# Low-rank feed-forward stage: chunks in pairs of row and column tiles, three samples in flight, output bias on GpSimd

### What is the reference?

```python
def _layernorm(x, axis=-1, eps=1e-05):
    m = jnp.mean(x, axis=axis, keepdims=True)
    v = jnp.var(x, axis=axis, keepdims=True)
    return (x - m) / jnp.sqrt(v + eps)

def _L3_ffn_ref(x, U1, V1, b1, U2, V2, b2):   # U1 256x64, V1 64x1024, U2 1024x64, V2 64x256
    P = jnp.einsum('bsd,dr->bsr', x, U1)
    H = jax.nn.gelu(jnp.einsum('bsr,rf->bsf', P, V1) + b1)
    Q = jnp.einsum('bsf,fr->bsr', H, U2)
    return jnp.einsum('bsr,rd->bsd', Q, V2) + b2

h = h + _L3_ffn_ref(_layernorm(h, axis=-1), L3_ffn_U1, ..., L3_ffn_b2)   # the last line: returned
```

### What was edited?

The stage is written anew. `u1` and `v2` are laid out twice side by side on the host and `v1` in pairs of chunks, so that `p` stands in both halves of the partitions. Two chunks of the way up go to the two halves of the rows of the array, two of the way back to the two halves of its columns; the product with `v2` adds the two halves of `q` up. The products with the row of ones are gone: GpSimd adds the bias to the stream ahead of time. The first two output tiles share one PSUM bank. Normalized samples and transposed tiles have two buffers, VectorE normalizes three samples ahead, and the order on TensorE is way up of sample n, output of n-1, transposes of n+2, first product of n+1, way back of n. The loops are written out, and a sample is stored with two transfers instead of three. Removed lines stand in the listing above and are left out here, but for the host's.

```diff
@@ -3039,128 +3039,212 @@
 def stage_low_rank(core, tag, u1_d, v1_d, b1_d, u2_d, v2_d, b2_d, out):
...
+    nc, psum, ident, h = core.nc, core.psum, core.ident, core.h
     R, F = 64, 1024
     CH = F // P
+    MISC_BANK, G_BANK, Q_BANK, Y_BANK = 0, 2, 6, 7
+    SIDES = [slice(x * R, (x + 1) * R) for x in range(2)]
     with ExitStack() as ctx:
         sb = lambda name, shape, dt=F32: ctx.enter_context(nc.sbuf_tensor(f"{tag}_{name}", shape, dt))
         sem = lambda name: core.semaphore(f"{tag}_{name}")
...
+        u1, v1, b1 = sb("u1", [P, DK, 2 * R]), sb("v1", [P, CH // 2, P]), sb("b1", [P, CH])
+        u2, v2, b2 = sb("u2", [P, CH, R]), sb("v2", [P, D]), sb("b2", [P, D])
+        xn = sb("xn", [P, 2, NT, D])
+        x_t = sb("x_t", [P, 2, DK, PAD])
+        p_t = sb("p_t", [P, SEQ])
         g_t = sb("g_t", [P, CH, SEQ])
...
+        q_t = sb("q_t", [P, SEQ])
         norm = Norm(core, ctx, tag)
         weights_loaded = sem("weights_loaded")
...
+        b2_added = sem("b2_added")
+        misc_filled = sem("misc_filled")
+        misc_drained = {who: sem(f"misc_drained_{who}") for who in ("act", "dve")}
+        g_filled, g_ready = sem("g_filled"), sem("g_ready")
+        q_filled, q_copied = sem("q_filled"), sem("q_copied")
+        y_filled, y_added = sem("y_filled"), sem("y_added")
         stored = sem("stored")
...
+        weights = [(u1[:, :, :], u1_d), (v1[:, :, :], v1_d), (b1[:, :], b1_d), (u2[:, :, :], u2_d), (v2[:, :], v2_d),
+                   (b2[:, :], b2_d.broadcast_to([P, D]))]
+        OWNER = {"xt": "act", "p": "dve", "y": "dve"}
+        FIRST = [("xt", 0, 0), ("xt", 1, 0), ("xt", 0, 1), ("xt", 1, 1), ("p", 0, 0)]
+        def beside(n):
+            items = [("y", 0, n - 1), ("xt", 0, n + 2), ("xt", 1, n + 2), ("p", 0, n + 1)]
+            return [x for x in items if 0 <= x[2] < NS]
+        bank = Bank([(item, OWNER[item[0]]) for items in [FIRST] + [beside(n) for n in range(NS + 1)] for item in items], 2)
+        def until_misc(engine, item):
+            engine.wait_ge(misc_drained[bank.who[item]], bank.count[item])
+        def misc_ready(engine, item):
+            engine.wait_ge(misc_filled, bank.filled(item))
+        def place(item):
+            return MISC_BANK + bank.slot(item)
         with nc.Block() as block:
             @block.sync
             def _(sp):
                 for dst, src in weights:
                     sp.dma_start(dst, src).then_inc(weights_loaded, 16)
...
+                for n in range(NS):
+                    sp.wait_ge(y_added, 2 * (n + 1))
+                    sp.dma_start(out[n, 0:2 * P, :].rearrange("(t p) d -> p t d", p=P), h[:, n, 0:2, :]).then_inc(stored, 16)
+                    sp.dma_start(out[n, 2 * P:SEQ, :], h[0:ROWS[2], n, 2, :]).then_inc(stored, 16)
+                sp.wait_ge(stored, 16 * 2 * NS)
             @block.gpsimd
             def _(pool):
...
+                for n in range(NS):
+                    norm.pool_rstd(pool, n)
+                    if n == 0:
+                        pool.wait_ge(weights_loaded, 16 * len(weights))
+                    pool.wait_ge(norm.xn_ready, NT * (n + 1))
+                    nc.gpsimd.tensor_tensor(h[:, n, 0:2, :], h[:, n, 0:2, :],
+                                            b2[:, :].unsqueeze(1).broadcast_to([P, 2, D]), ALU.add)
+                    nc.gpsimd.tensor_tensor(h[0:ROWS[2], n, 2, :], h[0:ROWS[2], n, 2, :], b2[0:ROWS[2], :],
+                                            ALU.add).then_inc(b2_added, 1)
             @block.tensor
             def _(pe):
...
+                def fill_beside(item):
+                    kind, j, n = item
+                    before = bank.previous(item)
+                    if before is not None:
+                        until_misc(pe, before)
+                    if kind == "xt":
+                        if j == 0:
+                            pe.wait_ge(norm.xn_ready, NT * (n + 1))
+                        for t in range(NT):
+                            last = nc.tensor.transpose(psum[:, place(item), t * P:(t + 1) * P],
+                                                       xn[:, n % 2, t, j * P:(j + 1) * P], ident[:, :])
+                    elif kind == "p":
+                        until_misc(pe, ("xt", 1, n))
+                        for k in range(DK):
+                            last = nc.tensor.matmul(psum[:, place(item), 0:SEQ], u1[:, k, :], x_t[:, n % 2, k, 0:SEQ],
+                                                    start=(k == 0), stop=(k == DK - 1))
+                    else:
+                        last = nc.tensor.matmul(psum[0:ROWS[2], place(item), 0:D], q_t[:, 2 * P:SEQ], v2[:, :],
+                                                start=True, stop=True)
+                    last.then_inc(misc_filled, 1)
+                def way_up(n, j):
+                    pair = CH // 2 * n + j
+                    if pair >= 2:
+                        pe.wait_ge(g_ready, 2 * (pair - 1))
+                    for x, rows in enumerate(SIDES):
+                        last = nc.tensor.matmul(psum[:, G_BANK + 2 * (pair % 2) + x, 0:SEQ], v1[rows, j, :], p_t[rows, :],
+                                                start=True, stop=True)
+                    last.then_inc(g_filled, 1)
+                def way_back(n):
+                    if n:
+                        pe.wait_ge(q_copied, n)
+                    for j in range(CH // 2):
+                        pe.wait_ge(g_ready, CH * n + 2 * j + 2)
+                        for x, columns in enumerate(SIDES):
+                            last = nc.tensor.matmul(psum[columns, Q_BANK, 0:SEQ], u2[:, 2 * j + x, :], g_t[:, 2 * j + x, :],
+                                                    start=(j == 0), stop=(j == CH // 2 - 1))
+                    last.then_inc(q_filled, 1)
+                def output(n):
+                    pe.wait_ge(q_copied, n + 1)
+                    if n:
+                        pe.wait_ge(y_added, 2 * n - 1)
+                    for t in range(2):
+                        last = nc.tensor.matmul(psum[:, Y_BANK, t * D:(t + 1) * D], q_t[:, t * P:(t + 1) * P], v2[:, :],
+                                                start=True, stop=True)
+                    last.then_inc(y_filled, 1)
+                for item in FIRST[:-1]:
+                    fill_beside(item)
                 pe.wait_ge(weights_loaded, 16 * len(weights))
...
+                fill_beside(FIRST[-1])
+                for n in range(NS + 1):
+                    if n < NS:
+                        until_misc(pe, ("p", 0, n))
+                        for j in range(CH // 2):
+                            way_up(n, j)
+                    if n:
+                        output(n - 1)
+                    for item in beside(n):
+                        fill_beside(item)
+                    if n < NS:
+                        way_back(n)
             @block.scalar
             def _(act):
...
                 nc.scalar.preload_act_table(ACT.Gelu_apprx_tanh)
...
+                def copy_x(item):
+                    if item[0] == "xt":
+                        _, k, n = item
+                        misc_ready(act, item)
+                        nc.scalar.activation(x_t[:, n % 2, k, :], psum[:, place(item), 0:PAD],
+                                             ACT.Copy).then_inc(misc_drained["act"], 1)
+                for item in FIRST:
+                    copy_x(item)
                 act.wait_ge(weights_loaded, 16 * len(weights))
...
+                for n in range(NS):
                     for c in range(CH):
...
+                        pair = CH // 2 * n + c // 2
+                        act.wait_ge(g_filled, pair + 1)
+                        nc.scalar.activation(g_t[:, c, :], psum[:, G_BANK + 2 * (pair % 2) + c % 2, 0:SEQ],
+                                             ACT.Gelu_apprx_tanh, bias=b1[:, c:c + 1]).then_inc(g_ready, 1)
+                    for item in beside(n):
+                        copy_x(item)
             @block.vector
             def _(dve):
...
+                def copy_p(n):
+                    item = ("p", 0, n)
+                    misc_ready(dve, item)
+                    nc.vector.tensor_copy(p_t[:, :], psum[:, place(item), 0:SEQ]).then_inc(misc_drained["dve"], 1)
+                def copy_q(n):
+                    dve.wait_ge(q_filled, n + 1)
+                    nc.vector.tensor_copy(q_t[:, :], psum[:, Q_BANK, 0:SEQ]).then_inc(q_copied, 1)
+                def add(n):
+                    dve.wait_ge(b2_added, n + 1)
+                    dve.wait_ge(y_filled, n + 1)
+                    stream = h[:, n, 0:2, :]
+                    nc.vector.tensor_tensor(stream, psum[:, Y_BANK, :].rearrange("p (t d) -> p t d", t=2), stream,
+                                            ALU.add).then_inc(y_added, 1)
+                    item = ("y", 0, n)
+                    misc_ready(dve, item)
+                    stream = h[0:ROWS[2], n, 2, :]
```

(56 more changed lines are left out.)

### Where does the old version spend its time?

How to read it: one execution, slowest core, us unless ns; L and a number is a source line. 1 busy time by engine, 2 the same in 40 slices (tenths; PEclk the granted TensorE clock), 3 DMA queues, 4 the chain that set the end, 5 groups by cost and what they waited for, 6 DMA issues and landing times. The chain is left out here.

```text
span 3487.2 us, 48765 instructions
## 1 busy us (share of the span) xinstructions
PE 3005.2 (86%) x15206; PEld 1838.7 (53%) x15207; DVE 1681.0 (48%) x5191; ACT 1342.0 (38%) x3505; POOL 340.4 (10%) x366
## 2 busy tenths in 40 slices
PE   4879988889985999977888457998999969999799
PEld 2535555545553666655565334665777734444344
DVE  2646666666664222227777664442111146667411
ACT  0124444444442233326777223222222236566321
POOL 0000000010001000022110011220000032120000
PEclk9679999999997999988999779999999979899766
DMA  8069000000002411110000001401010010000000
GB/s 145 12 205 303 1 9 9 9 9 1 9 9 89 164 33 33 33 57 19 17 9 1 4 15 58 167 31 52 32 33 32 30 47 17 9 17 1 11 13 16
DMA packets 117451, 153.38 MB, mean 44 GB/s; under 512 B 12728, under 2 KB 102221, under 8 KB 116781
## 3 DMA queue, kind: packets, MB, share of 16 engines
q1 hardware_dynamic: 76957, 94.65, 8.3%
q10 hardware_dynamic: 31120, 34.85, 3.9%
q0 software_dynamic: 9216, 21.84, 2.0%
HBM read 80.04 MB, written 71.26 MB: 43 GB/s over the span
## 5 line engine op out<-in xcount | busy, mean ns | idle before, releaser
L838 ACT ACTIVATE a_s<-a_s,a_neg_max 128x333 f32<-128x333 f32 x384 | 216.7, 565 | 376.0 <-DVE a_neg_max L878 376.0
L2864 ACT ACTIVATE a_e<-psum_banks 128x999 f32<-128x999 f32 x256 | 252.4, 1003 | 124.8 <-PE psum_banks L2794 122.2
L2029 PE MATMUL psum_banks<-f_w_up,f2b_x_t 128*128 x784 | 242.3, 462 | 0.7 <-ACT f2b_x_t L2049 0.6
L878 DVE CUSTOM_DVE_ANT_0 a_s<-psum_banks,a_bias 128x333 f32<-128x333 f32 x384 | 178.1, 501 | 78.0 <-PE psum_banks L751 70.2
L1284 ACT ACTIVATE a_s<-a_s,a_neg_max 128x205 f32<-128x205 f32 (+2 forms) x384 | 192.8, 507 | 23.0 <-DVE a_neg_max L1323 23.0
L2908 DVE TENSOR_REDUCE a_den<-a_e 128x4 f32<-128x1332 f32 x96 | 147.0, 1536 | 94.8 <-ACT a_e L2864 94.6
L2073 ACT ACTIVATE f0b_hid_t<-psum_banks,f0b_b_up 128x128 f32<-128x128 f32 x392 | 106.7, 383 | 208.6 <-PE psum_banks L2017 208.6
L2029 PEld LDWEIGHTS psum_banks<-f_w_up,f2b_x_t 128*128 128x128 f32 x784 | 146.2, 192 | 74.9 <-issue 3.0
L2042 PE MATMUL psum_banks<-f_w_down,f0b_hid_t 128*128 x784 | 180.1, 383 | 2.8 <-ACT f0b_hid_t L2073 2.7
L2029 PE MATMUL psum_banks<-f_w_up,f0b_x_t 128*128 x392 | 178.2, 598 | 0.7 <-ACT f0b_x_t L2049 0.7
L762 PE MATMUL psum_banks<-ident,a_s 128*128 128x128 f32 (+1 forms) x1152 | 161.1, 276 | 16.0 <-ACT a_p_t L830 14.4
(11 more groups left out here) (391 smaller groups left out, 5394.9 us busy)
## 6 DMA issues: line engine op xcount, KB each, us to landing
x_rows_dram<-h_stream SPq DMA_DIRECT2D x1, 21504.0 KB
y_rows_dram<-h_stream SPq DMA_DIRECT2D x1, 21504.0 KB, 128.1
f_w_up<-f_wgu_dram SPq DMA_DIRECT2D x8, 1408.0 KB, 13.1
f_w_up<-f_w_dram SPq DMA_DIRECT2D x8, 1024.0 KB, 10.0
f_w_down<-f_w_dram SPq DMA_DIRECT2D x8, 1024.0 KB, 11.2
f0b_x<-x_rows_dram ACTq DMA_DIRECT2D x49, 128.0 KB, 2.0
y_rows_dram<-f0b_y ACTq DMA_DIRECT2D x49, 128.0 KB, 1.7
f2b_x<-x_rows_dram ACTq DMA_DIRECT2D x49, 128.0 KB, 2.0
```

What stands on the lines that cost most here:

```text
L838: last = nc.scalar.activation(part, part, ACT.Exp, bias=neg_max[:, g % 2, t, x:x + 1], scale=-1.0, accum_out=row_sum[:, g % 2, t, x:x + 1])
L878: last = nc.vector.tensor_tensor_reduce(out=s[:, g % 2, x, t, :], in0=psum[:, S_BANK + 2 * (f % 2) + x, 0:SEQ], in1=w.bias[:, 2 * c + x, o ...
L2029: last = nc.tensor.matmul(psum[:, u, 0:HALF], x_t[:, k, :], plan.w_up[:, bass.ds(e, 1), k, u * HALF:(u + 1) * HALF].rearrange("p a f -> p ...
L2864: nc.scalar.activation(e[:, g % 2, first:first + BANKS, :], psum[:, b:b + BANKS, 0:SEQ], ACT.Exp, scale=SCALE).then_inc(scores_drained, 1)
```

### How fast was the old version?

| | us |
|---|---|
| median of 3 runs | 3484.7 (3483.92 to 3485.73) |
| the profiled execution's own time, and its span | 3489.03, 3487.2 |
| first instructions of the last stage | 3279.2 |
| start of the first product (line 3104) of two neighbouring samples | 3359.61, 3384.24 |
| last addition to the stream begins | 3483.4 |
| busy in the whole span: TensorE / VectorE / ScalarE / GpSimd | 3005.2 / 1681.0 / 1342.0 / 340.4 |
| granted TensorE clock, mean | 0.912 of full speed |

### What happened to the run time?

Change in run time: -3.2%.

| | before | after |
|---|---|---|
| median, us | 3485.22 (3483.92 to 3487.69, 4 runs) | 3375.44 (3371.02 to 3378.89, 4 runs) |
| ratio | | 0.9676, 95% interval 0.9661 to 0.9692 |
| profiled execution: its time, its span | 3489.03, 3487.2 | 3371.02, 3369.2 |
| last stage: table load of ScalarE to the end of the span | 3279.30 to 3487.2 = 207.9 | 3273.42 to 3369.2 = 95.8 |
| from one way up to the next | 24.7 | 9.8 |

The kernel is 110 us faster.

The account below looks back on a forecast made before the run. TensorE was taken to bound the last stage, at mean clock 0.64. Samples 92 us, beginning about 14, tail 5.5 and small waits 3 gave a 115 us stage, 93 saved: 3392 us, range 3370 to 3425.

Parts of the forecast that it names:

- the prediction priced it at 20 us: Last stage: the products adding the output bias, 20 us, leave TensorE for GpSimd.
- TensorE bounds the stage; a denser queue should hold the full clock: Last stage: TensorE, busy 23.75 of 25 us at clock 0.64, bounds it; denser work holds full clock, as the stage before does.
- Two samples at half clock and six at full, 92 us: Last stage's eight samples: about 16 us each at half clock, 10 us at full, 92 us together.
- The beginning: Start of the last stage: three samples normalized before the first copy, about 14 us until the way up.
- the tail: End of the last stage, after the samples: 5.5 us.
- small waits: Last stage: 3 us more beside samples, beginning and tail.
- the stage forecast (115): Whole last stage after the change: 115 us instead of 208, 93 saved.
- Such pairs run side by side: Way up and way back, 122 us in all: paired instructions on array halves overlap, about 0.3 us a pair in an attention stage.
- The strongest way to the other side: no overlap and the clock at half, about 3500 us: Last stage: pairs do not overlap, clock stays half, 26 us a sample, kernel about 3500 us; chance of slower 0.02.
- GpSimd has room for the additions: Last stage: GpSimd can take the bias additions; the second sample's rstd waits behind one at the beginning.

### Why was the prediction right in its size and incomplete in its reason?

**The main cause.** Of the 14.9 us saved for each sample (24.7 to 9.8), over half is the granted clock, which rose from 0.64 to 1.00, and the rest is less work and fewer waits. The split is an estimate. With the output bias kept on TensorE as products on 64 rows a sample took 15.6 us at the full clock. On one row, as the kernel before has them, the three outputs and three bias products follow one another more slowly: 3.67 us up to the next step against 2.78, both at the full clock. So the kernel before would take some 16.5 us a sample at the full clock. The clock is then 8.2 us of the 14.9. The rest by steady samples at the full clock: 1.9 for the bias products (16.5 to 14.6), 1.4 for the new order of work (14.6 to 13.2), 3.4 for the doubled layouts and the pairs (13.2 to 9.8).

**What held the clock down.** One part alone brought the whole clock back, and the prediction priced it at 20 us: taking the products with a row of ones, which add the output bias, off TensorE. Without them, in the otherwise untouched kernel, the clock was 1.00 from the second sample on; the stage fell from 207.9 to 134.6 us, 73 of the 112 us, and the kernel by 2.3% (ratio 0.9772, 0.9752 to 0.9793). But two other parts, each alone and with these products still on TensorE, brought much of the clock back too: the pairs with their doubled layouts (stage 129.3 us, 79 less) and the new order (152.1 us, 56 less, clock 0.91). These add up to far more than 112, for the clock is paid back once, by whichever part comes first: in the new order with narrow products, moving the bias was worth 26 us (152.1 to 126.0), not 73. So no part has a share of the 112 us of its own. No run keeps the bias products beside all the rest of the change, so what their removal is worth there is not known. And the kernel's own time does not part the new order from the old once the bias is on GpSimd (3390.97 to 3414.07 us against 3405.16 to 3415.92); only the sample times do.

**What about those products loses the clock.** Kept on TensorE, as many and as long, but on 64 rows of the array like the output products between which they stand, they left a stage of 150.8 us instead of 207.9. So 57 us hang on the one-row shape, of which some 7, by estimate, are the slower succession and the rest the clock. The other 16 us, to 134.6 without them, are about 8 for three more products (six instructions) in each sample and 8 for one stretch in which even this form lost the clock. At the full clock, products of alternating shape followed one another every 0.62 us and those of one shape every 0.43. The Trainium skill, "TensorEngine Tiling (Array Packing)", section Key Properties, says that changing the tiling mode drains TensorE; if going from 64 rows to one is such a change, the 0.62 against 0.43 us agree with that. Not settled is whether the clock follows these gaps or the little of the array that one row uses: no run has one-row products without a change of shape.

**"TensorE bounds the stage; a denser queue should hold the full clock."** TensorE was and is the bound. The denser queue, which is the step that the prediction's reason rests on, was neither needed nor enough. Alone, with the bias products still there, it gave 0.91 and lost the clock once a sample, right behind them. Without it, with only the bias on GpSimd, the clock was 1.00, with all the waits for the copies of `p` and `q` in place. The busy share did not tell the two clocks apart: TensorE was busy for 95% of the time at 0.64 before, is busy for 90% at 1.00 now, and with the bias on GpSimd alone it was 13.49 of 15 us, 90%, at 1.00. The prediction's own rows had it 95% busy at both clocks: 23.75 of 25 us at 0.64 in this stage, 18.91 of 20 at 1.00 in the one before. The Trainium skill, "TensorE: Matmul & The Clock Gate", section Part 1, says that the gate follows how busy TensorE has recently been; the busy share that a profile prints does not tell it here, and the measurement decides. That the same change also took the bias products away, for another reason, was luck for the forecast.

**"Two samples at half clock and six at full, 92 us."** This is the term that was mis-sized. The beginning was forecast at 14 us and took 14.2 (3273.4 to 3287.7), the tail at 5.5 and took 5.8. The eight samples took 75.7 us, not 92 and 3 of small waits. The clock rose at the end of the first way up, so that the two samples priced at 32 us took 10.3 and 10.2; the next four took 9.8 each with their waits, near the 10 forecast; and the last two, which have no further samples to prepare, took 8.5 and 7.5. That is the 19 us between the stage forecast (115) and measured (95.8), and most of the 17 us between 3392 and 3375.

**"Such pairs run side by side."** They do: the 16 way-back instructions take 2.46 us in pairs and 4.66 one after another at the same clock. The Trainium skill, "TensorEngine Tiling (Array Packing)", section Key Properties, says that different tiles can work in parallel, and the trace agrees. But at the full clock that is worth less than the 122 us of half-clock busy time suggested: taken out of the way up it costs 1.4 us a sample, since ScalarE's Gelu at 0.54 us a chunk sets the pace there, and out of both ways, with the narrow layouts, 3.4 us a sample (13.2 against 9.8).

**"The strongest way to the other side: no overlap and the clock at half, about 3500 us."** This tied together two things that need not go together. Without any overlap, with every product narrow, the new code held the full clock and took 3401.6 us (ratio 0.9744, 0.9709 to 0.9779).

**"GpSimd has room for the additions."** Right: 1.27 and 0.73 us for each sample, finished before VectorE's addition needs them. The rstd of the second sample did stand behind them and behind the bias load (VectorE idle for 3.0 us at the beginning), as forecast.

### What carries over to other kernels?

Before pricing a product by its busy time, look at the granted clock just behind it: a bias added as a product with one row of ones can cost several times its own length in the products that follow (20 us of such products cost 73 in the old order of work, 26 in the new one with narrow products). If the bias must stay on TensorE, give it the same rows as its neighbours (57 of the 73 us came back here by that alone). Price tile pairs at the full clock and against the engine that drains them, and when several parts of a change can each restore a lost clock, test each by itself, as their gains do not add.

### What did the runs show of the hardware?

- The granted clock did not follow the busy share in the profile: 95% busy at 0.64, 90% busy at 1.00, with the same narrow products in both, and in the second the one-row products gone and the bias added by GpSimd.
- Four chunks on one half of the columns followed by four on the other overlap in part although they are issued one after the other: 3.6 us for 16 instructions, against 4.66 in one half and 2.46 in turn.
- Whether the clock is lost can change from sample to sample in identical work: in the old order with a wide first product and output, but no pairs, it was 0.66, 0.87, 0.70, then three times 1.00, then 0.89.
- A product with one row between products on 64 or 128 rows followed at 0.62 us (two instructions, 256 columns, full clock), one on 64 rows between products on 64 at 0.43.
